# A third buffer for z, a ring of twelve chunks, and loads and stores in halves

## The edit

z gets three buffers instead of two, and VectorE writes z of chunk g once TensorE is done with chunk g - 3. The ring has twelve chunks instead of thirteen. Each chunk is loaded and stored in two halves of four rows, with a semaphore for the store of each half; readers of a chunk still wait for both halves of its load. A store is issued after each half's evacuation, and a half is loaded when the half that lay there is stored.

```diff
-AHEAD = 13
+AHEAD = 12
+Z_BUFFERS = 3
...
-        z = sb("z", [P, 2, SUB, ROW])
+        z = sb("z", [P, Z_BUFFERS, SUB, ROW])
...
-        stored = [sem(f"stored{k}") for k in range(AHEAD)]
+        stored = [sem(f"stored{k}") for k in range(2 * AHEAD)]
...
         def landed(engine, g):
-            engine.wait_ge(loaded[g % AHEAD], 16 * (g // AHEAD + 1))
+            engine.wait_ge(loaded[g % AHEAD], 32 * (g // AHEAD + 1))
...
-            def load(g):
+            def load(p):
+                g, h = divmod(p, 2)
                 img, c = divmod(g, SUBS)
-                sp.dma_start(flat(img, SUB * c, SUB),
-                             x[img, c * CHUNK:(c + 1) * CHUNK].rearrange("(p n) -> p n", p=P)
-                             ).then_inc(loaded[g % AHEAD], 16)
+                chunk = x[img, c * CHUNK:(c + 1) * CHUNK].rearrange("(p h n) -> p h n", p=P, h=2)
+                sp.dma_start(flat(img, SUB * c + PAIR * h, PAIR), chunk[:, h]).then_inc(loaded[g % AHEAD], 16)
...
-                load(g)
+                load(2 * g)
+                load(2 * g + 1)
...
-            for g in range(AHEAD, NSUB):
-                img, c = divmod(g - AHEAD, SUBS)
-                sp.wait_ge(stored[g % AHEAD], 16 * (g // AHEAD))
-                load(g)
-                if c == 2 and 0 < img < B - 1:
+            for p in range(2 * AHEAD, 2 * NSUB):
+                img, j = divmod(p - 2 * AHEAD, 2 * SUBS)
+                sp.wait_ge(stored[p % (2 * AHEAD)], 16 * (p // (2 * AHEAD)))
+                load(p)
+                if j == 5 and 0 < img < B - 1:
...
-            def store(g):
+            def store(p):
+                g, h = divmod(p, 2)
                 img, s = divmod(g, SUBS)
-                act.wait_ge(evacuated, 2 * (g + 1))
-                act.dma_start(out[g], flat(img, SUB * s, SUB)).then_inc(stored[g % AHEAD], 16)
+                act.wait_ge(evacuated, p + 1)
+                act.dma_start(out[g, :, PAIR * ROW * h:PAIR * ROW * (h + 1)], flat(img, SUB * s + PAIR * h, PAIR)
+                              ).then_inc(stored[p % (2 * AHEAD)], 16)
...
-                if p % 2 == 1:
-                    store(p // 2)
+                store(p)
...
-                if g > 1:
-                    dve.wait_ge(mixed_a, 2 * (g - 1))
-                dve.tensor_tensor(z[:, g % 2, :, 1:ROW - 1], q_rows(s, 0, SUB)[:, :, 1:ROW - 1],
+                if g >= Z_BUFFERS:
+                    dve.wait_ge(mixed_a, 2 * (g - Z_BUFFERS + 1))
+                dve.tensor_tensor(z[:, g % Z_BUFFERS, :, 1:ROW - 1], q_rows(s, 0, SUB)[:, :, 1:ROW - 1],
                                   q_rows(s, 1, SUB)[:, :, 2:ROW], ALU.add).then_inc(s_ready, 1)
```

More of the change, by code:

```diff
@@ L336, in _ @@
                     statistics(img + 1 + after, k)
-            for k in range(AHEAD):
-                act.wait_ge(stored[k], 16 * ((NSUB - k + AHEAD - 1) // AHEAD))
+            for k in range(2 * AHEAD):
+                act.wait_ge(stored[k], 16 * ((2 * NSUB - k + 2 * AHEAD - 1) // (2 * AHEAD)))
         @block.vector
@@ L357, in correct_first @@
                 g = SUBS * img
-                rows = z[:, g % 2].rearrange("p r (t c) -> p r t c", c=BLOCK)
+                rows = z[:, g % Z_BUFFERS].rearrange("p r (t c) -> p r t c", c=BLOCK)
                 dve.wait_ge(first_z_ready, img + 1)
@@ L462, in stencil @@
                 dve.wait_ge(s_ready, g + 1)
-                zs = z[:, g % 2, :, 1:ROW - 1]
+                zs = z[:, g % Z_BUFFERS, :, 1:ROW - 1]
                 dve.scalar_tensor_tensor(out=zs, in0=rows_of(img, SUB * s, SUB)[:, :, 1:ROW - 1], scalar=5.0, in1=zs,
@@ L569, in mix @@
                 w_aa, w_ab, w_ba, w_bb = w[:, 0:CA], w[:, CA:C], w[:, C:C + CA], w[:, C + CA:MIX]
-                rows = z[:, g % 2, PAIR * h:PAIR * (h + 1), :].rearrange("p r (t c) -> p t r c", c=BLOCK)
+                rows = z[:, g % Z_BUFFERS, PAIR * h:PAIR * (h + 1), :].rearrange("p r (t c) -> p t r c", c=BLOCK)
                 zt = rows[:, :, :, 1:1 + W]
```

## What the kernel has to compute

```
def _L0_conv_ref(x, merge_w, merge_b):
    lap = [[0, -1, 0], [-1, 4, -1], [0, -1, 0]]          # per channel
    edges = conv_general_dilated(x, lap_k, padding=1, feature_group_count=192)
    out = x + edges
    y = conv_general_dilated(out, merge_w, padding='VALID')   # 1x1, 192 -> 192
    return y + merge_b[None, :, None, None]

x = x + _L0_conv_ref(_gn(x), L0_conv_merge_w, L0_conv_merge_b)   # _gn: 32 groups, eps 1e-5
```

## Where the time went without the edit

| what | value |
|---|---|
| median of three runs | 1401.16 us (1401.04 to 1402.24) |
| the profiled execution's own time | 1401.49 us |
| span of the profile | 1399.7 us |
| busy, whole span: PE, DVE, ACT | 1359.7, 1343.4, 1296.8 us |
| busy, 200 to 400 us: PE, DVE, ACT | 198.51, 198.28, 192.70 us of 200 |
| busy, 600 to 800 us: PE, DVE, ACT | 197.93, 197.95, 190.24 us of 200 |
| busy, 1000 to 1200 us: PE, DVE, ACT | 198.21, 197.93, 192.26 us of 200 |
| chain that ended last | DVE 52%, PE 26%, issue 19%, DMA 2% |
| HBM read and written | 211.57 MB and 204.47 MB, 297 GB/s over the span |

### Profiler output for the unedited kernel

How to read it: one execution, slowest core, us unless ns; L and a number is a source line. 1 busy time by engine, 2 the same in 40 slices (tenths; PEclk the granted TensorE clock), 3 DMA queues, 4 the chain that set the end, 5 groups by cost and what they waited for, 6 DMA issues and landing times.

```text
span 1399.7 us, 18115 instructions
## 1 busy us (share of the span) xinstructions
PE 1359.7 (97%) x7212; PEld 436.8 (31%) x7212; DVE 1343.4 (96%) x701; ACT 1296.8 (93%) x1560; POOL 0.2 (0%) x4
## 2 busy tenths in 40 slices
PE   5999999999999999999999999999999999999997
PEld 1323233332322333333332332333233332332322
DVE  4799999999999999999999999999999999999995
ACT  6999999999999999999999999999999999999764
POOL 0000000000000000000000000000000000000000
PEclk8899999999999999999999999999999999999999
DMA  9778897878888788787978988888787888887334
GB/s 397 311 280 296 319 355 289 314 293 295 319 284 333 286 334 337 275 329 272 338 275 306 325 313 308 285 340 331 298 300 308 300 306 309 297 322 264 160 143 178
DMA packets 39541, 417.22 MB, mean 298 GB/s; under 512 B 4384, under 2 KB 4640, under 8 KB 6688
## 3 DMA queue, kind: packets, MB, share of 16 engines
q1 hardware_dynamic: 21024, 211.58, 43.7%
q10 hardware_dynamic: 18432, 204.48, 35.4%
HBM read 211.57 MB, written 204.47 MB: 297 GB/s over the span
## 4 chain that ended last, share of the span: by engine, by line
DVE 52%; PE 26%; issue 19%; DMA 2%; DVEq 0%; SPq 0%; ACT 0%; ACTq 0%
DVE z L457 23%; DVE q L447 19%; DVE z L464 7%; PE ps L580 5%; PE ps L598 5%; PE ps L585 4%; PE ps L591 4%; PE ps L581 4%; DMA ring<-x_dram 2%; PE xsum L520 1%; DVE q L445 1%; PE xsum L510 0%; DVE q L435 0%; DVE pairs L395 0%; DVE pairs L382 0%
## 5 line engine op out<-in xcount | busy, mean ns | idle before, releaser
L457 DVE TENSOR_TENSOR z<-q 128x3104 f32<-128x3104 f32 x128 | 434.2, 3392 | 4.4 <-PE ps L581 1.0
L464 DVE SCALAR_TENSOR_TENSOR z<-ring,z 128x3104 f32<-128x3104 f32 x128 | 434.1, 3392 | 3.8
L447 DVE TENSOR_TENSOR q<-ring 128x3112 f32<-128x3112 f32 (+1 forms) x128 | 424.8, 3319 | 0.3 <-issue 0.3
L231 ACT COPY ps<-ring 128x1536 f32<-128x1536 f32 x256 | 374.2, 1462 | 22.0
L242 ACT ACTIVATE ring<-ps,bias 128x1024 f32<-128x1024 f32 x256 | 284.3, 1110 | 34.2 <-PE ps L581 19.5
L580 PE MATMUL ps<-z,wts 128*128 128x512 f32 x512 | 284.3, 636 | 7.3 <-DVE z L464 6.5
L593 PE MATMUL ps<-z,wts 64*64 64x512 f32 x1024 | 280.6, 605 | 0.0
L591 PE MATMUL ps<-z,wts 64*64 64x512 f32 x1024 | 280.5, 605 | 0.0
L585 PE MATMUL ps<-z,wts 64*64 64x512 f32 x1024 | 272.5, 604 | 0.0
L581 PE MATMUL ps<-z,wts 128*128 128x512 f32 x512 | 266.0, 600 | 0.0
L212 ACT ACTIVATE unused<-ring 128x2048 uint8<-128x2048 f32 x128 | 246.8, 1928 | 12.7 <-DMA ring<-x_dram 12.4
(11 more groups left out here) (67 smaller groups left out, 597.3 us busy)
## 6 DMA issues: line engine op xcount, KB each, us to landing
ring<-x_dram SPq DMA_DIRECT2D x128, 1560.0 KB, 8.8
out_dram<-ring ACTq DMA_DIRECT2D x128, 1560.0 KB, 8.1
edges<-x_dram SPq DMA_DIRECT2D x15, 390.0 KB, 12.2
const<-consts_dram SPq DMA_DIRECT2D x1, 689.0 KB, 14.3
edges<-x_dram SPq DMA_DIRECT2D x2, 195.0 KB, 18.7
```

What stands on the lines that cost most here:

```text
L231: act.copy(ps[:, p % 2, :, :].rearrange("p t (r c) -> p t r c", c=W), rows).then_inc(seeded, 1)
L447: dve.tensor_tensor(q_rows(s, 1, whole)[:, :, 1:ROW], rows_of(img, r, whole)[:, :, 1:ROW], rows_of(img, r + 1, whole)[:, :, 0:ROW - 1], AL ...
L457: dve.tensor_tensor(z[:, g % 2, :, 1:ROW - 1], q_rows(s, 0, SUB)[:, :, 1:ROW - 1], q_rows(s, 1, SUB)[:, :, 2:ROW], ALU.add).then_inc(s_rea ...
L464: dve.scalar_tensor_tensor(out=zs, in0=rows_of(img, SUB * s, SUB)[:, :, 1:ROW - 1], scalar=5.0, in1=zs, op0=ALU.mult, op1=ALU.subtract).th ...
```

## A guess before measuring

The prediction took VectorE, busy 99% from 200 to 1200 us, to bound the steady part. From 1401.2 us it took 1.0 for the third buffer and 2.0 for the end, giving 1398.2 us, range 1391 to 1411.

## Timing with the edit

Change in run time: +1.3%.

The changed kernel takes 1419.95 us (median of four runs, 1415.89 to 1424.62) against 1401.13 before: 1.0131 of it, 95% interval 1.0118 to 1.0143, so 18.8 us slower. The runs also lie further apart than the 1.2 us of before. The profiled execution took 1415.89 us, the shortest of the four; its span is 1414.0.

A forecast was written before the change was run, and what follows sets the result against it.

The forecast's parts named there:

- The ring's lead: Sums of the tenth chunk ahead: about 14 us left for evacuation, store and load; halves need 9.6, so no cost.
- the strongest way to the other side: Halves land hardly sooner than whole chunks, sums 1 us late in three places an image: about 1417 us; slower given 0.24.
- Halving a transfer: Chunk loads and stores: halves were taken to land in half the time of whole ones, 8.1 and 8.8 us.
- The third buffer: VectorE's first pass into z no longer waits for TensorE to finish the chunk two back: saves about 1 us.
- The end: Last store, alone for 5.8 us: first half sent one pair earlier leaves half the bytes, saving an estimated 2 us.
- Further stores at no cost: 128 further stores on ScalarE cost little, since that engine does not set the time.

## Review

### Why the prediction was wrong

The prediction was 1398 us, within 1391 to 1411: 1 us from the third buffer of z, 2 us from the halves at the end, and no cost from the shorter ring. The kernel took 1419.95 us, 18.8 more than before.

The main cause of the 18.8 us is the ring of twelve chunks. TensorE sums channels of the tenth chunk ahead, and with twelve places that chunk's load waits for the store of the chunk two back instead of three. In the changed kernel 25 sums waited for such a load from 100 to 1340 us, 30.5 us of weight loads (up to 5.3 each), and in eight of these waits the matmuls stood idle too, 12.7 us in all; in the kernel before, none waited in the same stretch. With halves and two buffers of z, thirteen chunks took 1400.3 us and twelve 1424.4: that is the ring alone. With all of the change kept and the far sums spread later, the waits went and the kernel took 1398.9 us. With whole transfers, a ring of twelve and three buffers it took 1489.6. So neither the halves nor the third buffer costs the time.

Point by point:

- **The ring's lead, where the prediction failed.** It set 14 us as the time left for an evacuation, a store and a load, took 9.6 for them on the condition that halves land in half the time, with 1.1 us for the evacuation, and so put the ring's cost at nothing. The 14 was right: 14.1 us at the longest wait. The 9.6 was not. Stores of halves took 5.7 us and loads 6.1 by the median, where whole ones took 8.4 and 8.6: about a third less, not half. And at the longest wait the store was issued 2.46 us into that time, not 1.1, as ScalarE first finished a pass of squares and evacuated both parts of the half. That makes 14.3 us, with no room left, and landings of up to 10.2 and 10.4 us put it far over. The prediction did name this cost, as the strongest way to the other side: 45 sums late by 1 us each, less 27.5 us of slack, gives about 1417 us. That the outcome lies near is luck in the size: 25 sums were late by 0.2 to 5.3 us, and the halves landed a third sooner, not hardly sooner.
- **Halving a transfer.** The Trainium skill, "DMA: Bandwidth & Descriptors", section "Anatomy of one DMA — SWDGE (gpsimd) path", fits a transfer's time as a fixed 2.0 us and the bytes at 436 GB/s, so that half the bytes are not half the time; by that an estimate for 780 KB is 3.8 us, and 5.7 for 1560 KB. It is fitted for another issuing path. The direction agrees with the traces; the medians here, with 83 to 86% of the DMA engines' time taken, lie 1.9 to 2.9 us above it.
- **The third buffer, about 1 us.** Right as far as the runs can tell: with the far sums later, three buffers took 1398.9 us and two 1399.4, with intervals that overlap. VectorE's wait for TensorE had been 1.0 us in all. The weight loads' wait for z was the faster engine's spare time: it fell from 23.9 us with two buffers to 11.3 with three, and the time did not follow.
- **The end, 2 us.** Right in direction, somewhat too large. From the issue of the last store to the end of the span went 5.7 us before (1393.97 to 1399.7), 4.1 with halves and thirteen chunks (1395.19 to 1399.3), and 4.4 with halves, twelve chunks and the sums read later (1392.70 to 1397.1).
- **Further stores at no cost.** None that could be told: halves alone took 0.9993 of the time before, interval 0.9984 to 1.0003.

The prediction's sum, 1398.2 us with no cost for the ring, lies close to the 1398.9 of the kernel with the far sums later. But that kernel also has another order of sums, and what the order is worth by itself is not shown.

How the late sums reach the time is seen in the other engines, which have little room to make up a loss: in the changed kernel TensorE, VectorE and ScalarE work 97, 95 and 92% of the span. While TensorE's matmuls stood, ScalarE waited for the part of the mix that comes behind these sums (44.8 us, against 21.7 before), ended its passes for the next image's statistics late, and VectorE waited for these at the images' borders, 9.3 + 6.1 us, where before it had no such wait. From 100 to 1340 us VectorE was idle for 25.4 us against 11.5 before: 13.9 us of the 14.3 by which the profiled span grew.

### What to carry to other kernels

Before a buffer of a ring is given up for something else, take the furthest read ahead, follow its path back (last use, evacuation, store, load), and sum it with the slow landings of the trace, not with the medians and not scaled by size. Here a buffer that was worth at most about half a microsecond was paid for with a chunk of lead whose loss cost 19 us, and 24 with two buffers. Where the lead is short by a little, moving the far reads later can give the time back: here four of the table's entries moved later (and one sooner), and 1419.95 us became 1398.9.

### What the runs showed of the hardware

The longest wait for a load cost TensorE its clock as well. In the changed kernel TensorE's matmuls stood idle for 4.36 us before 1032.10; the windows around it (us; busy us and instructions of PE, PEld, DVE, ACT, POOL; granted clock, DMA share, GB/s):

```profile
1015.00:1025.00 10.00, 10.00 (x60) 3.22 (x56) 9.93 (x4) 9.74 (x12) 0.00 (x0) 1.00 0.88 297
...
1032.00:1035.00 3.00, 2.90 (x8) 0.62 (x10) 2.97 (x2) 0.00 (x0) 0.00 (x0) 0.50 0.58 199
1035.00:1038.00 3.00, 3.00 (x12) 0.56 (x12) 2.97 (x2) 1.94 (x2) 0.00 (x0) 0.56 0.78 293
1038.00:1045.00 7.00, 7.00 (x40) 2.22 (x32) 6.96 (x4) 6.15 (x7) 0.00 (x0) 1.00 0.52 146
```

After the idle time the granted clock was 0.50 and 0.56 for six microseconds, the lower of its two levels (1.2 GHz) for most of it, and then full again. The matmuls of lines 601 and 602 took 1.06 us instead of 0.59 there. As an estimate from these rows, the wait cost some 2.8 us more (6 us at a mean of 0.53). The Trainium skill, "TensorE: Matmul & The Clock Gate", section "What's actually happening", has the two levels and the fall after an idle time; this trace agrees. Over the whole span, though, the granted clock was no lower than before the change (0.99 in both profiled executions), so the kernel as a whole did not lose more clock than before.
